# A new order for Sync's transfers and two neighbours in a convolution with local attention

### What is the reference?

```python
z = _gn(x)
pooled = z.reshape(B, h, 2, w, 2, C).mean(axis=(2, 4))
a = pooled.reshape(B, h * w, C) @ attn_w.T + attn_b
a = softmax(a.reshape(B, h * w, 8, 9, 9).transpose(0, 2, 1, 3, 4) * scale, axis=-1)
v = einsum('blpi,poi->blpo', unfold(z, 3, 1, 2), Wp)      # 9 taps of each window, each with its weights
o = einsum('bnlpq,bnlqd->bnlpd', a, v.reshape(B, h * w, 9, 8, 32).transpose(0, 3, 1, 2, 4))
y = fold(o, (H, W), 3, 1, 2)                              # overlapping windows are summed
out = x + y @ proj_w.T + proj_b
```

### What does the change do?

On Sync, a step first stores the probabilities of column t+2, then issues its half of v's regroup for column t+1, then the loads of x for column t+5, and then loads the probabilities of column t+2 (before: regroup, probability loads of column t+1, store of column t+2, loads of x). The loads therefore go into the buffer that the combine of column t reads. In the unrolled steps an explicit wait on that combine stands ahead of them; in the loops, the loads of x ahead of them wait for the split of x in step t. On VectorE that split now stands behind the eviction of the fourth combine part, and that eviction ahead of the softmax. On TensorE the fourth combine part goes ahead of the logits.

```diff
--- before.py
+++ after.py
@@ -275,8 +275,10 @@
                 sp.dma_start(dst, tl[:, k]).then_inc(s_as, 16)
 
             def load_probs(t):
-
-                k = ring(t, 2)
+                k = ring(t, 2)
+
+                if isinstance(t, int):
+                    wait(sp, s_c, 4 * (t - 1))
                 wait(sp, s_as, lin(t, 16, 16))
                 for n in range(GT + 1):
                     lo, hi = max(0, 2 * n - 2), min(GR, 2 * n + 1)
@@ -302,14 +304,14 @@
             sp.wait_ge(s_scr, 48)
 
             def step(t):
+                if present(t + 2):
+                    store_probs(t + 2)
                 if present(t + 1):
                     move_v(sp, t + 1, 0, NG // 2)
-                if present(t + 1):
-                    load_probs(t + 1)
-                if present(t + 2):
-                    store_probs(t + 2)
                 if present(t + 5) and not (isinstance(t, int) and t + 5 < 2):
                     load_x(t + 5)
+                if present(t + 2):
+                    load_probs(t + 2)
 
             run(sp, step)
 
@@ -506,10 +508,9 @@
                     v_group(t + 2, 1)
                 if here:
                     combine(t, 2)
+                    combine(t, 3)
                 if present(t + 3):
                     logits(t + 3)
-                if here:
-                    combine(t, 3)
                 if ahead:
                     v_group(t + 2, 2)
                 if present(t + -1):
@@ -730,18 +731,15 @@
                 here, behind = present(t), present(t + -1)
                 if here:
                     y_out(t, 0)
-                if present(t + 3):
-                    x_lo(t + 3)
-                if here:
                     y_out(t, 1)
                 if behind:
                     res_add(t + -1, 0)
                 if here:
                     y_out(t, 2)
+                    y_out(t, 3)
                 if present(t + 3):
+                    x_lo(t + 3)
                     softmax_in(t + 3)
-                if here:
-                    y_out(t, 3)
                 if behind:
                     res_add(t + -1, 1)
                 if present(t + 3):
```

### What did one profiled run look like?

The page is one execution under the profiler, slowest core; times in us unless marked ns, Lnnn a source line. Parts: engine busy times, 40 slices in busy tenths (PEclk is TensorE's granted clock), DMA queues, the critical chain, the costliest instruction groups (busy, mean ns, idle before and its releaser), DMA issues.

```text
span 5094.5 us, 150314 instructions
## 1 busy us (share of the span) xinstructions
PE 4476.4 (88%) x56848; PEld 3590.9 (70%) x56848; DVE 3567.5 (70%) x6996; ACT 1570.7 (31%) x3334; POOL 2187.8 (43%) x1807
## 2 busy tenths in 40 slices
PE   0003999999999999999999999999999999999998
PEld 0002777777777777777777777777777777777776
DVE  7887666666666766666766767667667666776774
ACT  0001333333333333333333333333333333333332
POOL 0002444444444444444444544444444444444443
PEclk9999999999999999999999999999999999999999
DMA  9784777787778877777778877778778777877785
GB/s 360 308 351 161 224 224 226 226 229 228 226 221 228 230 223 221 228 219 228 228 226 230 232 225 226 227 224 229 223 218 229 223 230 228 231 229 225 225 228 166
DMA packets 1000694, 1179.74 MB, mean 232 GB/s; under 512 B 416580, under 2 KB 863944, under 8 KB 995784
## 3 DMA queue, kind: packets, MB, share of 16 engines
q1 hardware_dynamic: 715400, 607.59, 39.8%
q0 software_dynamic: 110656, 402.70, 24.3%
q10 hardware_dynamic: 174080, 160.50, 13.8%
HBM read 627.02 MB, written 220.18 MB: 166 GB/s over the span
## 4 chain that ended last, share of the span: by engine, by line
PE 59%; SPq 21%; DMA 10%; issue 5%; DVE 4%; ACT 1%; DVEq 0%; POOL 0%; ACTq 0%
PE psv L424 23%; PE psc L466 15%; PE psp L477 12%; SPq L286 11%; SPq L231 10%; PE psl L450 8%; DMA agvg<-scr_probs 6%; DMA agvg<-in_x 4%; DVE res L616 2%; ACT vtok L567 1%; PE psx L486 1%; DVE slab L616 1%; DVE slab L623 1%; DVE agvg L652 0%; DVEq L616 0%
## 5 line engine op out<-in xcount | busy, mean ns | idle before, releaser
L466 PE MATMUL psc<-agvg 126*32 126x78 f32 x40960 | 1204.0, 251 | 122.9 <-DMA agvg<-scr_probs 83.9
L466 PEld LDWEIGHTS psc<-agvg 126*32 126x32 f32 x40960 | 962.3, 112 | 416.5 <-issue 375.4
L367 POOL TENSOR_TENSOR res<-res,pb 128x1024 f32<-128x1024 f32 (+1 forms) x256 | 640.4, 2502 | 1331.7 <-DVE res L725 1315.8
L424 PE MATMUL psv<-wvh,xl 128*128 128x256 f32 (+1 forms) x3072 | 1189.9, 387 | 7.9 <-ACT vtok L561 5.6
L424 PE MATMUL psv<-wvl,xh 128*128 128x256 f32 (+1 forms) x3072 | 1038.9, 338 | 18.1 <-issue 18.1
L424 PE MATMUL psv<-wvh,xh 128*128 128x256 f32 (+1 forms) x3072 | 1037.1, 338 | 0.0
L477 PE MATMUL psp<-wp,y 128*128 128x256 f32 x4096 | 996.7, 386 | 2.1 <-DVE res L725 2.1
L565 ACT ACTIVATE vtok<-psv,vscale 128x256 f32<-128x256 f32 x768 | 363.8, 474 | 1692.1 <-PE psv L424 1692.1
L477 PEld LDWEIGHTS psp<-wp,y 128*128 128x128 f32 x4096 | 757.9, 190 | 148.6 <-issue 45.0
L561 ACT ACTIVATE vtok<-psv,vscale 128x256 f32<-128x256 f32 x768 | 338.8, 475 | 1325.6 <-issue 1083.0
L424 PEld LDWEIGHTS psv<-wvh,xl 128*128 128x128 f32 x3072 | 579.5, 189 | 152.3 <-issue 87.2
(11 more groups left out here) (70 smaller groups left out, 3973.8 us busy)
## 6 DMA issues: line engine op xcount, KB each, us to landing
agvg<-in_x SPq DMA_DIRECT2D x32, 4096.0 KB, 12.7
slab<-in_x POOLq DMA_DIRECT2D x256, 512.0 KB, 5.6
xraw<-in_x SPq DMA_DIRECT2D x512, 256.0 KB
res<-in_x POOLq DMA_DIRECT2D x254, 512.0 KB, 7.1
out_y<-res POOLq DMA_DIRECT2D x254, 512.0 KB
agvg<-vtok ACTq DMA_DIRECT2D x1024, 126.0 KB
agvg<-vtok SPq DMA_DIRECT2D x1024, 126.0 KB
scr_probs<-tl SPq DMA_DIRECT2D x256, 324.0 KB, 3.4
```

The costliest lines, as they stand in the source:

```text
L367: nc.gpsimd.tensor_tensor(tile, tile, pb[:].unsqueeze(1).unsqueeze(1).broadcast_to([P, 2, n, C]), ALU.add).then_inc(s_rb, 1)
L424: last = nc.tensor.matmul(psv[:, bank, at * C:(at + n) * C], x_part[:, k, 2 * a + row, first:first + P], w_part[:, a, ki, kj].rearrange("p ...
L466: last = nc.tensor.matmul(psc[part, s % 2, n // 4, 3 * GR * (g - g0):3 * GR * (g - g0 + 1)], vg[0:KP, k, g, n * HD:(n + 1) * HD], probs[:, n],
```

### How long did it take before?

| what | value |
|---|---|
| time, median of 3 | 5085.02 us (5069.92 to 5087.97) |
| profiled execution | 5096.31 us, its span 5094.5 us |
| TensorE matmul busy | 4476.4 us, 88% of the span |
| VectorE busy | 3567.5 us, 70% |
| ScalarE busy | 1570.7 us, 31% |
| GpSimd busy | 2187.8 us, 43% |
| granted TensorE clock, mean | 0.996 |
| chain that ended last | PE 59%, Sync's queue 21%, DMA 10%, issue 5% |

### What was predicted before the run?

The prediction took Sync's row of transfers to bound the kernel, narrowly over TensorE. 5085 less 84 us of probability-load waits gives 5001; about 10 us given back makes 5010 us, between 4975 and 5060.

### Faster or slower?

Faster: a run takes 1.5% less time than it did.

The kernel with the change takes 5005.74 us (5000.32 to 5014.58) against 5084.88 us before: 79 us less, a ratio of 0.9852 with a 95% interval of 0.9827 to 0.9876. The profiled execution after has a span of 5013.0 us, 81.5 us less than before.

The account below looks back on a forecast made before the run.

Parts of the forecast that it names:

- Sync's row bounded the step: Sync's row of transfers bounds the kernel narrowly over TensorE; probability loads end 83.9 of 122.9 us idle before the combine.
- no gain comes from TensorE's work: On TensorE, the logits' 2.45 us and all other work stay, so no gain comes from them.
- waits that the earlier combine uncovers: At TensorE's combine: about 10 us of the gain given back for newly uncovered waits.
- slack of v's regroup: On Sync's row: v's regroup, with an estimated 3.1 us of landing, is in some 5 us before the combine.
- The route by which the kernel could have become slower: Sync's row slips beyond 5 us; combine waits another 0.5 us for v in 256 steps: about 5130 us; slower 0.05.

### Why was the prediction right, and where its reasons fell short?

The forecast of 5010 us (4975 to 5060) held: 5005.74 us against 5084.88 before. Of its reasons the main one was right and one was wrong. That the number came out so near was luck: it left a gain out and gave too little back for new waits, and the two errors nearly cancelled.

**The cause.** Two gains act together. The larger is that the probability loads left the loop of v's regroup, loads and combine: TensorE's wait for them went from 83.9 us to nothing, with the whole change as with Sync's new row alone. Worth in time: with Sync's row and VectorE's order new, but TensorE's logits still between the third and the fourth combine part, the kernel took 5029.0 us, 0.991 of the time before, 46 us less. The second is TensorE's own order, the fourth combine part right behind the third, worth the other 29 us.

**Right: Sync's row bounded the step, and the loads were what stood in it.** The wait stood in 108 of the 256 steps. With TensorE and VectorE reordered but Sync's row as before, it grew to 118.0 us and the kernel gained 21 us only, although TensorE had 66 us less to do: a TensorE that is done sooner gains little while the load comes when it comes. Sync's new row with the old orders took the whole wait away and gained 36 us. The two make 57 us apart and 75 to 79 us together, a difference of about the size of the noise in these three measurements, so that each needs the other is shown by the wait that grew and not by this sum.

**Wrong: that no gain comes from TensorE's work.** The forecast said that the logits and all other work of TensorE stay. The matmuls stay, but their order costs. With the fourth combine part right behind the third, TensorE is busy for 4410.0 us in place of 4476.4, and the undisturbed step takes 17.03 us in place of 17.33. With that one swap undone and all else new, busy time went back to 4472.7 us. The timeline of TensorE's weight loads shows where, first of the kernel before and then of the kernel after:

```profile
2515.23 0.73 PEld L466 LDWEIGHTS psc<-agvg 126*32 126x32 f32 x32
2516.12 1.93 PEld L450 LDWEIGHTS psl<-wa,pooled 128*128 128x128 f32 x8 [0.17 <-issue]
2518.50 0.73 PEld L466 LDWEIGHTS psc<-agvg 126*32 126x32 f32 x32 [0.45 <-issue]
2519.40 0.19 PEld L424 LDWEIGHTS psv<-wvh,xl 128*128 128x128 f32 x1 [0.17 <-issue]
```

```profile
2531.04 1.52 PEld L468 LDWEIGHTS psc<-agvg 126*32 126x32 f32 x64
2532.74 1.93 PEld L452 LDWEIGHTS psl<-wa,pooled 128*128 128x128 f32 x8 [0.17 <-issue]
2534.75 0.19 PEld L426 LDWEIGHTS psv<-wvh,xl 128*128 128x128 f32 x1
```

The combine loads weights of 32 columns, the logits and the v products weights of 128. At each change from one kind to the other the next weights are not loaded ahead: 0.45 us from the logits to the combine, 0.17 us from the combine to the logits or to v. From the logits to v there is no such gap (0.08 us, as between two of the logits). The price depends on what goes before: behind v's last matmuls the combine's weights come 0.14 us late (median of the trace). Before, this stretch had three changes of kind between the third combine part and v; after, it has one. The combine's weights differ from the others in rows too, 126 against 128, and which of the two counts no run shows. The Trainium skill, page "TensorEngine Tiling (Array Packing)", section "Tiling Modes", says that changing the tiling mode drains TensorE. The gaps of 0.45 and 0.17 us agree with that; the drain itself has no record here.

**Mis-sized: what comes back.** The forecast gave back 10 us for waits that the earlier combine uncovers. TensorE's waits for nothing that the profile shows, nearly all of them in the step behind a loop's jump back, grew by 112.2 - 55.5 = 56.7 us. They are the jump's: with loops of 12 steps, and so half the jumps, they fell to 48.9 us and the kernel to 0.973 of the time before. The granted clock fell with them: TensorE stood up to 3.8 us there, and its mean clock went from 0.996 to 0.989, so the time at 1.2 GHz, by 2 x (1 - clock) x span, went from about 41 to about 110 us; what that cost was not measured apart. With loops of 12 steps the change is worth 130 us instead of 79, and the swap on TensorE alone 68 us instead of 29.

**The sum.** The spans of the two profiled executions close on these numbers. 83.9 us of waits for the load went, and 66.4 us of TensorE's busy time; 56.7 us behind the jumps came, and 12.1 us for v. That makes 81.5 us, as the spans differ (5094.5 to 5013.0). The forecast had 84 less 10, 74 us. The 66.4 us that it left out and the 69 us for which it gave 10 back nearly cancel. What it reasoned for, the gain without TensorE's order, measured 46 us and not 74; the kernel of that gain alone took 5029.0 us, still within the range.

**The slack of v's regroup was smaller than forecast.** The regroup was put at 5 us ahead of its combine, with 3.1 us of landing borrowed from the probability load. By the landings in the traces, v is in about 2.2 us before its first combine part after the change and was 4.6 us before it ahead of the change (medians). The chain of the kernel after goes through the landing in nine of the steps, and it took 6.0 to 7.8 us there, in one of them 7.43 with the combine 0.21 us behind it. TensorE's waits for v are 12.1 us in all, 11 times. The route by which the kernel could have become slower was the right one, and was at work, at a tenth of the price that it was given.

**Open.** Why the waits behind a jump are longer when TensorE's order is the short one was not settled: they were 69.6 us with the logits between the combine parts and 112.2 us with the parts together, at 40 rounds of the loops each. What is waited for there was not changed by any run, but the traces point one way. The page has a queue of instructions that moved 8.81 MB after, in packets that begin some 8.7 us apart (median). In one step two of them begin at 2540.3 and 2544.8 us, and TensorE resumes from its waits at 2543.09 and 2547.14. It is so throughout: of 64 waits of this kind longer than 0.3 us in the kernel after, 51 end 2.2 to 3.0 us after such a packet begins, where one in ten would by chance; in the kernel before it is 32 of 48. That points to the fetch of instructions behind the jump. Nor were the store's place ahead of the regroup or VectorE's order tried by themselves; the 46 us include both.

### What carries over to other kernels?

When a transfer is waited for a little in many steps, ask what issues it and what stands before it in that queue: loading one step further ahead took the whole wait away without one transfer fewer. Count as costs of TensorE's order the places where the size of the stationary tile changes, and put parts of one kind side by side. After a gain, look at the step behind a loop's jump by itself: with the other waits gone it was the largest left, and a loop body twice as long brought another 1.2% of the time before. In the kernel before the change the same edit brought 0.1%, within the noise, and its TensorE still waited 86.6 us for the load.

### What was unexpected of the hardware?

- A combine part behind the logits starts 0.34 us later than v does there: from the start of the logits to the start of what follows the median is 2.38 us before and 2.04 us after.
- One jump back of a loop held TensorE for 3.29 us and then 0.59 us, and the clock stood at 1.2 GHz for 6.8 us behind it; that step took 23.40 us, its neighbours 17.0.
- Sync's 14 probability loads took 7.54 us to issue when they began right behind both halves of the regroup, and 5.33 us in the kernel after, where they begin some 3 us behind Sync's half (medians of the traces 7.2 and 5.5 us). Why was not tried.
